# Value products of two cross attentions: one head per matmul in quarters of the array, in place of pairs of heads in halves

**Profile.** One profiled execution on the slowest core, in us unless ns is written; L12 is line 12 of the kernel. 1 busy time (PEld: TensorE's weight loads), 2 busy tenths in 40 slices (PEclk: granted clock), 3 DMA queues, 4 the chain that ended last, 5 costly groups with the idle time before them and its releaser, 6 DMA issues. The chain is left out here.

```text
span 2561.7 us, 44459 instructions
## 1 busy us (share of the span) xinstructions
PE 2332.1 (91%) x17354; PEld 1491.6 (58%) x17354; DVE 1651.5 (64%) x3198; ACT 1248.1 (49%) x2071; POOL 809.9 (32%) x660
## 2 busy tenths in 40 slices
PE   8885789999979889999999999699789999998898
PEld 6763556666654455656665666355456666666554
DVE  6976365555448756888888854654666666554577
ACT  3334145444444225555555553676345555554465
POOL 6610142242205202331233300055444454342253
PEclk9997899999999989999999999899999999999999
DMA  4202344233204047677776563133322222120221
GB/s 117 68 1 93 95 118 107 70 84 103 63 22 146 0 122 138 127 138 127 148 152 129 110 118 75 39 99 99 103 65 70 72 78 83 48 65 22 67 96 58
DMA packets 358593, 226.42 MB, mean 88 GB/s; under 512 B 289913, under 2 KB 326610, under 8 KB 358386
## 3 DMA queue, kind: packets, MB, share of 16 engines
q1 hardware_dynamic: 355314, 215.20, 34.5%
q0 software_dynamic: 3072, 8.39, 1.1%
HBM read 114.87 MB, written 0.52 MB: 45 GB/s over the span
## 5 line engine op out<-in xcount | busy, mean ns | idle before, releaser
L100 PE MATMUL PS<-hot 128*128 128x512 f16 x460 | 138.8, 439 | 82.4 <-DVE l0a_g L1119 17.5
L3951 POOL TENSOR_TENSOR l2x_rows<-l2x_rows,l2x_one 128x256 f16<-128x256 f32 (+1 forms) x91 | 90.9, 1025 | 378.9 <-DVE l2x_rows L1507 352.0
L4055 PE MATMUL PS<-l2x_rows,l2x_pth 128*128 128x512 f16 x832 | 200.4, 379 | 1.0 <-DVE l2x_mean L4264 0.9
L3709 DVE CUSTOM_DVE_ANT_0 l1x_junk<-PS,l1x_bias 128x1024 bf16<-128x1024 f32 (+1 forms) x128 | 123.3, 991 | 95.7 <-PE PS L3369 94.8
L4257 DVE TENSOR_TENSOR l2x_pl<-l2x_sc,l2x_ph 128x1664 f16<-128x1664 f32 x64 | 124.7, 1948 | 44.1 <-ACT l2x_ph L4134 43.4
L3709 DVE CUSTOM_DVE_ANT_0 l3x_junk<-PS,l3x_bias 128x1024 bf16<-128x1024 f32 (+1 forms) x128 | 123.6, 991 | 42.3 <-PE PS L3369 41.1
L4152 ACT ACTIVATE l2x_meanT<-PS 128x256 f32<-128x256 f32 x64 | 24.5, 383 | 250.0 <-PE PS L4017 250.0
L4242 DVE CUSTOM_DVE_ANT_0 l2x_sc<-PS,l2x_bias 128x1665 f32<-128x1665 f32 x64 | 120.9, 1889 | 38.2 <-issue 37.0
L3579 ACT ACTIVATE l3x_pT<-PS 128x512 f32<-128x512 f32 x144 | 84.5, 593 | 120.3 <-PE PS L3415 117.7
L100 PEld LDWEIGHTS PS<-hot 128*128 128x128 f16 x460 | 45.6, 109 | 154.0 <-issue 41.8
L4009 PE MATMUL PS<-l2x_kh,l2x_qth 128*128 128x512 f16 (+1 forms) x512 | 132.0, 339 | 1.5 <-issue 1.5
(11 more groups left out here) (867 smaller groups left out, 6231.0 us busy)
## 6 DMA issues: line engine op xcount, KB each, us to landing
l2f_unit<-in_L_ffn_units_dram SPq DMA_DIRECT2D x36, 384.0 KB, 3.0
l3f_unit<-in_L_ffn_units_dram SPq DMA_DIRECT2D x34, 384.0 KB, 2.9
l1x_kst<-l1x_kh SPq DMA_DIRECT2D x128, 100.1 KB, 2.2
l3x_kst<-l3x_kh SPq DMA_DIRECT2D x128, 100.1 KB, 2.2
l2x_rows<-in_ctx_dram SPq DMA_DIRECT2D x8, 1536.0 KB
l1x_ctx<-in_ctx_t_dram SPq DMA_DIRECT2D x7, 1601.0 KB, 7.3
l3x_ctx<-in_ctx_t_dram SPq DMA_DIRECT2D x7, 1601.0 KB, 6.6
l1x_kst<-l1x_kl SPq DMA_DIRECT2D x64, 100.1 KB, 2.2
```

What stands on the lines that cost most here:

```text
L100: self.nc.tensor.matmul(self.PS[:, bank, :], self.hot[:, 0:P], self.hot[:], start=True, stop=True)
L3709: v.tensor_tensor_reduce(junk[:, slot(it), 0:n], slot_banks(it)[:, 0:n], bias[:, 0 if normed else b % 2, at:at + n], 1.0, LOWEST, ALU.add, ...
L3951: last = nc.gpsimd.tensor_tensor(high[:, at], of[:, at], one[0:p, at].unsqueeze(2).unsqueeze(3).to_broadcast([p, i, NC, P]), ALU.mult)
L4055: nc.tensor.matmul(PS[:, ACC, :], pth[:, u % 2, m, :], rows2[:, b % 2, :, :, m, :], start=(m == 0), stop=False)
```

**Starting point.**

| what | us |
|---|---|
| time, median of 3 runs (lowest to highest) | 2571.61 (2571.34 to 2571.94) |
| span of the profiled execution | 2561.7 |
| TensorE (PE) busy in it | 2332.1 (91%) |
| VectorE (DVE) busy | 1651.5 (64%) |
| ScalarE (ACT) busy | 1248.1 (49%) |
| value products, second block: first and last start | 382.4 to 752.7 |
| value products, fourth block: first and last start | 1900.6 to 2321.6 |
| value products, each of the two: 1664 records, busy | 110.9 |
| one record of them: mean | 0.276 |

**Computes.**

```python
q = (x @ Wq + bq).reshape(B, Lq, H, D).transpose(0, 2, 1, 3)      # H = 16, D = 16, Lq = 64
k = (y @ Wk).reshape(B, Ly, H, D).transpose(0, 2, 1, 3)           # Ly = 1601
v = (y @ Wv).reshape(B, Ly, H, D).transpose(0, 2, 1, 3)
q = _l2norm(q) * scale_mul
k = _l2norm(k)
attn = jnp.einsum('bhqd,bhkd->bhqk', q, k) + attn_bias
attn = jax.nn.softmax(attn, axis=-1)
oup = jnp.einsum('bhqk,bhkd->bhqd', attn, v)
oup = oup.transpose(0, 2, 1, 3).reshape(B, Lq, C)
return oup @ Wo + bo
```

**Patch.** The values are stored head by head, each with its own column of ones (17 columns), and one matmul takes one head: 17 stationary columns by 64 moving columns. The result goes to the quarter of the partitions that is `h % 4`, at column block `h // 4`. A tile then has 16 matmuls in place of 8, and the sums fill 256 columns of the bank in place of 512. The copy `R` out of the bank, the transposes of `E` (2 in place of 4) and the division on VectorE (one instruction in place of two) follow that. The rows of the output weight are put in the new order of heads on the host.

```diff
-    VW = F + 1
+    VW = DH + 1
+    Q4 = P // 4
+    HG = H // G2
...
-        v33 = sb("v33", [P, 2, KT, R, VW])
+        v33 = sb("v33", [P, 2, KT, H, VW])
...
                     elif kind == "E":
                         pe.wait_ge(raw_copied, b + 1)
-                        for i in range(UG):
+                        for i in range(2):
                             last = nc.tensor.transpose(PS[:, bank, i * P:(i + 1) * P], raw[:, i * P:(i + 1) * P], k.ident[:])
...
-                    for i in range(UG):
-                        u = g * UG + i
-                        at = (u % 2) * S
-                        last = nc.tensor.matmul(PS[at:at + VW, PV_BANK + b % 2, (u // 2) * P:(u // 2 + 1) * P],
-                                                v33[0:n, b % 2, m, u, :], pT[0:n, (b * KT + m) % 2, g, i * P:(i + 1) * P],
-                                                start=(m == 0 and u < 2), stop=(m == KT - 1), skip_group_check=True)
+                    for i in range(HG):
+                        h = g * HG + i
+                        at = (h % 4) * Q4
+                        last = nc.tensor.matmul(PS[at:at + VW, PV_BANK + b % 2, (h // 4) * S:(h // 4 + 1) * S],
+                                                v33[0:n, b % 2, m, h, :], pT[0:n, (b * KT + m) % 2, g, i * S:(i + 1) * S],
+                                                start=(m == 0 and h < 4), stop=(m == KT - 1), skip_group_check=True)
...
-                            v33[0:part, b % 2, VT * c:VT * c + m, :, 0:F],
-                            slot_banks(it)[0:part, 0:m * D].rearrange("p (m r f) -> p m r f", m=m, r=R), ACT.Copy,
+                            v33[0:part, b % 2, VT * c:VT * c + m, :, 0:DH],
+                            slot_banks(it)[0:part, 0:m * D].rearrange("p (m h f) -> p m h f", m=m, h=H), ACT.Copy,
...
-                        nc.scalar.activation(raw[:], PS[:, PV_BANK + b % 2, :], ACT.Copy).then_inc(raw_copied, 1)
+                        nc.scalar.activation(raw[:, 0:2 * P], PS[:, PV_BANK + b % 2, 0:2 * P], ACT.Copy).then_inc(raw_copied, 1)
...
-                        back = PS[:, 2 * slot(it), :].rearrange("p (u f) -> p u f", f=S)
-                        link(v.reciprocal(rec[:, b % 2, :], back[:, :, F]))
-                        for g in range(2):
-                            half = slice(g * S, (g + 1) * S)
-                            last = v.tensor_tensor(o[half, b % 2, :, :], back[half, :, g * DH:(g + 1) * DH],
-                                                   rec[half, b % 2, :].unsqueeze(2).to_broadcast([S, R, DH]), ALU.mult)
-                        last.then_inc(read[slot(it)], 1)
+                        back = PS[:, 2 * slot(it), 0:2 * P].rearrange("p (j f) -> p j f", f=Q4)
+                        link(v.reciprocal(rec[:, b % 2, :], back[:, :, DH]))
+                        v.tensor_tensor(o[:, b % 2, :, :], back[:, :, 0:DH], rec[:, b % 2, :].unsqueeze(2).to_broadcast([P, R, DH]),
+                                        ALU.mult).then_inc(read[slot(it)], 1)
...
-        return w.reshape(H // 2, 2, D // H, D).transpose(1, 0, 2, 3).reshape(2, P, D)
+        return w.reshape(2, 2, 4, D // H, D).transpose(1, 0, 2, 3, 4).reshape(2, P, D)
```

More of the change, by code:

```diff
@@ L3116, in context_attention @@
         one = sb("one", [P, NC])
-        q3 = v33[:, 1, :, :, :].rearrange("p m r f -> p (m r f)")[:, 0:NT * R * 3 * F].rearrange(
+        q3 = v33[:, 1, :, :, :].rearrange("p m h f -> p (m h f)")[:, 0:NT * R * 3 * F].rearrange(
             "p (t r j f) -> p t r j f", t=NT, r=R, j=3)
@@ L3598, in _ @@
                 v.memset(both_wide[:], 0.0)
-                v.memset(v33[:, 0, :, :, F], 1.0).then_inc(constants, 1)
+                v.memset(v33[:, 0, :, :, DH], 1.0).then_inc(constants, 1)
                 for j, (at, n) in enumerate(halves):
@@ L3665, in item @@
                         if c == 1:
-                            v.memset(v33[:, 1, :, :, F], 1.0).then_inc(constants, 1)
+                            v.memset(v33[:, 1, :, :, DH], 1.0).then_inc(constants, 1)
                             dve.wait_ge(q_act, 2)
```

**Estimate beforehand.** TensorE was taken to bound both stages; 0.31 us saved in each of 208 tiles frees 64 us, three quarters counted as 48 us, with a microsecond or two at most from batch ends, giving 2524 us, range 2500 to 2592 us.

**Effect.** New time over old: 0.9723, so faster.

| what | before | after |
|---|---|---|
| time, median (lowest to highest), us | 2571.48 (2570.64 to 2571.94, 4 runs) | 2501.65 (2501.07 to 2506.73, 4 runs) |
| ratio to before, 95% interval | | 0.9723 (0.9708 to 0.9739) |
| profiled span, us | 2561.7 | 2499.3 (time of that execution 2501.07) |
| second block, first to last start of the value products | 370.3 | 333.2 |
| fourth block, the same | 421.0 | 386.9 |

A forecast was written before the change was run, and what follows sets the result against it.

The forecast's parts named there:

- TensorE bounds both stages, so what the value products lose comes off the time.: Both stages: TensorE busy 57.98 of 60 and 95.47 of 100 us at full clock, so value products lie on the path.
- Two halves already run side by side, and the loads are hidden.: Value products before: 128 full-array float32 columns would take 0.12 us, so two halves overlap; loads of 33 columns are hidden.
- A record would start every 16 to 18 ns, held by issue.: Value products after: 0.016 to 0.018 us a record, 0.54 us a tile for 0.85; 208 tiles free 64 us of TensorE.
- The 0.85 us of records and the 0.20 us of gap: A tile's value products before: records take 0.85 us, to become 0.54; the 0.20 us gap stays.
- Three quarters of it reach the time.: Of 64 us freed, 48 us count: VectorE has little slack at two score halves, and exponentials must finish before bank reuse.
- The shorter end of the batch adds a microsecond or two.: Each batch's end: the shorter copy and fewer transposes add a microsecond or two at most.
- The other side, two at a time or 32 ns of issue, 2607 us.: Value products: at most two overlap, or 0.032 us issue each; a tile takes 1.02 us, kernel 2607 us; slower 0.24.

**Why the prediction was right, and what it undersized.**

The kernel went from 2571.48 to 2501.65 us. The prediction said 2524 us, with a range from 2500 to 2592 us: right in its direction and in the mechanism of the gain, 22 us short of the gain, with the time just above the lower end of the range.

The main cause of the gain is that float32 matmuls at four column positions of the array stream four at a time, where before they streamed two at a time. With the same 17 by 64 matmuls, only put at two positions, the kernel took 2574.06 us beside 2577.44 us for the kernel before (ratio 0.9970 to 1.0001). At one position, where the heads are written over each other and only the time has a meaning, it took 2758.31 us (one run). From one to two to four positions a record started every 56.2, 27.4 and 13.6 ns. A position is a part of the array's columns and of the PSUM partitions at once, and no run shows which of the two has the room. The Trainium skill says in TensorEngine Tiling (Array Packing), Tiling Modes, that tiles at different positions work independently and that the array can be cut into four of 128 rows by 32 columns; the traces agree, with the factor of 4.1 from one position to four.

**TensorE bounds both stages, so what the value products lose comes off the time.** Right. Its busy time in the two stages fell by 89.6 us and the stages got 71.2 us shorter, at a granted clock of 1.00 before and after.

**Two halves already run side by side, and the loads are hidden.** Right. It was read from a full-array float32 product of 256 columns (0.23 us a record) beside 53 ns for 128 columns in halves. The run at two positions with half the columns per record and loads of 17 columns had 27.4 ns, half of it, and the run at one position had 56.2 ns, about twice that.

**A record would start every 16 to 18 ns, held by issue.** This is the term that was mis-sized. It measured 13.6 ns. At one position the same record took 56.2 ns, and a quarter of that is 14.1 ns: the whole time is streaming, and nothing came on top for issue. The trace shows the records start in groups of four, within 20 ns, and each group some 56 ns after the one before, so issue alone goes faster than 13.6 ns. The 16 ns came from fp16 products in 64x64 pieces, which had two positions and 64 columns; they don't show a limit of issue, since in this kernel float32 records at four positions started faster. So a tile saved 0.43 us, not 0.31, and TensorE 89 us, not 64. (The 0.85 us of records and the 0.20 us of gap that the prediction gave a tile of before come to 1.05 us, where the trace has 1.00; only the difference of the records entered the sum.) The Trainium skill, in TensorE: Matmul & The Clock Gate, Back-to-back issue gap, gives a floor of about 25 ns for one matmul of up to 64 columns; by that figure 32 records would take about 0.80 us, an estimate, and the change would have brought next to nothing. The trace has 0.42 us from the first to the last start, so that floor doesn't hold for matmuls at different column positions.

**Three quarters of it reach the time.** The share was nearly right, 71.2 of 89.6 us, four fifths; the reasons given for it explain only a small part, so the share came out in part by luck. What was lost is 18.3 us of new idle time of TensorE. The prediction named VectorE's reading of the two score halves of the row maxima and the exponentials. The wait of these scores for VectorE is 8.9 us in the fourth block before and after. What is new from the two named causes is 3.1 us in the fourth block, where the values wait for a PSUM slot that VectorE reads for the row maxima, and 0.5 us in the second, where scores wait for the exponential: 3.6 of the 18.3 us. The rest is of other kinds. In the second block it is the split of the context on GpSimd (3.1 us), small waits at the turned scores (2.6 us with no releaser shown, a wait of which the kernel at two positions has 3.8 us though its stages are no shorter, and 1.2 us for the added bias) and VectorE's read of a key slot (1.3 us more), in the fourth ScalarE's reading of a PSUM slot ahead of the values (5.3 us) and a transfer of the keys (1.1 us). At the slower end nothing is lost: from one position to two TensorE's busy time in the stages fell by 179.4 us, and the stages by 179.6 us.

**The shorter end of the batch adds a microsecond or two.** About right: with the longer copy, the four transposes and the split division put back alone, the kernel took 2507.22 us, its ratio to before overlapping that of the change, and its stages were 2.5 us longer.

**The other side, two at a time or 32 ns of issue, 2607 us.** It did not come. Two at a time would by itself have left the time as it was, as the prediction says one sentence later: the kernel at two positions, where 32 small records cost no more than 16 large ones, took 0.9986 of the time before. The 2607 us needed 32 ns of issue for each record, and records started every 13.6 ns at four positions and every 27.4 ns at two.

The terms together: forecast were 64 us less work, 16 us of it lost, 48 us in the time. Measured were 89.6 us less work, 18.3 us more waits, 71.2 us in the stages, and 70 us by the times. Another 3.1 us lie between the stages of the two profiles (1147.9 and 1144.8 us) and weren't followed.

**What to carry to other kernels.**

Before a product with few stationary columns is packed with a neighbour of which half is thrown away, count the column positions that run at once, not the useful share of each matmul: here 16 heads of 17 columns at four positions cost half of 8 pairs of 33 at two, for the same number of moving columns. To forecast such a change, take the record distance of one product in the trace, check against a full-array one how many stream at once, and scale by the number of positions. Once the bound engine gets shorter in a stage where others are half busy, expect a part of it to come back as small waits of many kinds; here it was a fifth.

**What the hardware showed that was not expected.**

- Small float32 records, each with its own load, started every 13.6 ns when spread over four column positions, where a single position gave 56.2 ns; no cost of issue was seen down to that, and four of them started within 20 ns.
- The order of the positions hardly matters within a burst: with four records in a row for one quarter in place of two the distance was 14.5 ns, and the time 2507.4 us with a ratio of 0.9726 to before.
- The profiled execution of the kernel before reached the second block's value products 12 us sooner than that of after, without the wait of ScalarE in the first layer (18.0 us after) that all other traces have, in code that no version changes; why is not known. Single profiles should be compared by stage, not by span.
